# A Mamba and SwiGLU block: u times D by TensorE in PSUM, one product by z on VectorE, waits by block, new beats

**Trace summary.** One profiled execution on the slowest core, in us unless ns is written; L12 is line 12 of the kernel. 1 busy time (PEld: TensorE's weight loads), 2 busy tenths in 40 slices (PEclk: granted clock), 3 DMA queues, 4 the chain that ended last, 5 costly groups with the idle time before them and its releaser, 6 DMA issues.

```text
span 2012.5 us, 32213 instructions
## 1 busy us (share of the span) xinstructions
PE 1704.8 (85%) x9864; PEld 1257.4 (62%) x9864; DVE 1777.2 (88%) x2077; ACT 1611.3 (80%) x2717; POOL 1652.5 (82%) x1620
## 2 busy tenths in 40 slices
PE   7778888988988898788987889888798988888678
PEld 3456566666666576566655666566566755666567
DVE  4889898898989989898898989989898998988985
ACT  5886978879697887978879788787978879788674
POOL 2788797897979888797897979889798887979871
PEclk9989999999999999999999999999999999999889
DMA  7213122141321314122141321214122040311100
GB/s 249 96 43 126 43 95 95 40 139 43 116 74 64 106 43 147 43 95 95 33 147 43 116 74 64 106 43 147 43 95 95 33 146 33 119 63 42 52 22 22
DMA packets 82105, 165.57 MB, mean 82 GB/s; under 512 B 9857, under 2 KB 27521, under 8 KB 81938
## 3 DMA queue, kind: packets, MB, share of 16 engines
q1 hardware_dynamic: 80786, 161.43, 23.0%
q10 hardware_dynamic: 1152, 2.10, 0.3%
HBM read 87.47 MB, written 8.91 MB: 48 GB/s over the span
## 4 chain that ended last, share of the span: by engine, by line
PE 38%; POOL 26%; DVE 14%; issue 10%; ACT 9%; DMA 1%; DVEq 1%; ACTq 0%; SPq 0%; POOLq 0%
POOL dbu L1114 17%; DVE h L1284 9%; PE fill L595 8%; PE fill L586 5%; PE ht_lower L655 5%; PE fill L566 5%; PE ht_upper L655 5%; PE y_upper L679 4%; POOL xr L1125 3%; DVE acc L1296 3%; POOL kb L1104 3%; PE fill L530 2%; POOL delta L290 2%; PE fill L519 2%; ACT kb L901 2%
## 5 line engine op out<-in xcount | busy, mean ns | idle before, releaser
L1114 POOL TENSOR_TENSOR dbu<-du,brep 128x512 f32<-128x512 f32 x1024 | 1328.9, 1322 | 276.7 <-DVE h L1284 240.8
L1284 DVE TENSOR_TENSOR_SCAN h<-da,carry,dbu 128x512 f32<-128x512 f32 x960 | 1197.9, 1273 | 100.8 <-ACT da L974 92.8
L974 ACT ACTIVATE da<-delta,a_s 128x512 f32<-128x512 f32 x960 | 653.1, 688 | 105.3 <-DVE h L1284 104.7
L983 ACT ACTIVATE gt<-ht_upper,ct 128x512 f32<-128x512 f32 x512 | 348.7, 681 | 170.3 <-PE ht_upper L655 167.8
L1296 DVE SCALAR_TENSOR_TENSOR acc<-ht_lower,ct,acc 128x512 f32<-128x512 f32 x480 | 349.8, 729 | 41.0 <-PE ht_lower L655 40.9
L655 PE MATMUL ht_upper<-ident,h 128*128 128x128 f32 x2048 | 323.0, 281 | 61.1 <-DVE h L1284 51.8
L655 PEld LDWEIGHTS ht_upper<-ident,h 128*128 128x128 f32 x2048 | 246.0, 144 | 192.5 <-DVE h L1284 94.7
L655 PE MATMUL ht_lower<-ident,h 128*128 128x128 f32 x2048 | 318.2, 279 | 38.5 <-DVE acc L1296 34.4
L655 PEld LDWEIGHTS ht_lower<-ident,h 128*128 128x128 f32 x2048 | 244.9, 144 | 111.8 <-issue 59.4
L679 PE MATMUL y_upper<-ident,gt 128*128 128x128 f32 x2048 | 313.2, 276 | 1.4 <-ACT gt L983 1.4
L679 PEld LDWEIGHTS y_upper<-ident,gt 128*128 128x128 f32 x2048 | 245.8, 143 | 1.6 <-ACT gt L983 1.6
(11 more groups left out here) (189 smaller groups left out, 1781.9 us busy)
## 6 DMA issues: line engine op xcount, KB each, us to landing
brep<-b_rows SPq DMA_DIRECT2D x127, 512.0 KB, 3.7
xs<-xin SPq DMA_DIRECT2D x242, 256.0 KB, 2.5
xr<-x SPq DMA_DIRECT2D x16, 512.0 KB, 4.2
xt_s<-x_t SPq DMA_DIRECT2D x15, 512.0 KB, 5.0
out<-xr SPq DMA_DIRECT2D x15, 512.0 KB, 3.4
win_s<-w_in SPq DMA_DIRECT2D x2, 512.0 KB, 5.3
h<-xin SPq DMA_DIRECT2D x4, 256.0 KB, 4.9
h<-xin ACTq DMA_DIRECT2D x4, 256.0 KB, 5.6
```

Of the source, the lines that this page charges most:

```text
L974: nc.scalar.activation(dst[:, :], delta[:, par, m, :], ACT.Exp, scale=a_s[:, m, n:n + 1])\
L983: nc.scalar.activation(gt[:, (n * UPPER + k) % GT, :], ht_upper[:, :], ACT.Copy, scale=ct[:, par, k, n:n + 1])\
L1114: nc.gpsimd.tensor_tensor(dbu[:, beat % DBU, :], du[:, par, m, :], brep[:, n // PIECE % 2, n % PIECE, :], ALU.mult).then_inc(dbu_ready, 1)
L1284: nc.vector.tensor_tensor_scan(h[:, n % 2, m, 0:T], da[beat % 2][:, :] if slot is None else da_ahead[:, slot, :], dbu[:, beat % DBU, :], c ...
```

**Timings so far.**

- median of 3 executions: 2014.46 us (2013.94 to 2040.08)
- profiled execution, its own time: 2014.55 us
- its span in the trace: 2012.5 us
- mean granted clock of TensorE: 0.969 of full speed
- PE / DVE / ACT / POOL busy: 85% / 88% / 80% / 82%

**Computes.**

```python
def mamba(x, W_in, conv_w, conv_b, W_x, W_dt, b_dt, A_log, W_out, D):   # D_MODEL 256, D_INNER 512, 16 states
    x_in, res = jnp.split(x @ W_in, 2, axis=-1)
    u = silu(causal_depthwise_conv(x_in, conv_w, conv_b))                # 4 taps
    dt, Bm, Cm = jnp.split(u @ W_x, [16, 32], axis=-1)
    delta = softplus(dt @ W_dt + b_dt)
    A = -jnp.exp(A_log)
    # for each time step and state: h = exp(delta * A) * h + delta * Bm * u ; y = sum over states of h * Cm
    y = selective_scan(u, delta, A, Bm, Cm) + u * D
    return y * silu(res) @ W_out

def swiglu(x, wg, wu, wd):                                               # hidden size 768
    return (silu(x @ wg.T) * (x @ wu.T)) @ wd.T

x = layernorm(x + mamba(x, ...))       # x is 4 x 2048 x 256, float32
x = layernorm(x + swiglu(x, ...))
```

**Modification.** TensorE adds u times D to y in PSUM, as a matmul by a 128x128 matrix with D on its diagonal; VectorE multiplies two blocks at once out of PSUM by z, and GpSimd's products by z and VectorE's multiply-adds by D are gone. TensorE waits for single blocks where it waited for a whole set. All tables of beats are set anew. The tail multiplies straight out of PSUM in the same way.

```diff
-FILL_AT = {"xin0": (0, 1), "xin1": (1, 1), "xin2": (2, 3), "yt0": (5,), "yt1": (6,), "xin3": (6, 6), "conv0": (7,),
-           "o0": (13, 13, 13, 15), "conv1": (14,), "o1": (17, 17, 17, 17), "o2": (17, 18, 18, 18), "conv2": (18,),
-           "o3": (19, 19, 19, 20), "res0": (21, 21), "conv3": (21,), "res1": (24, 26), "res2": (26, 26),
-           "res3": (27, 29), "x1t0": (34,), "x1t1": (34,), "gate0": (34, 34), "gate1": (34, 34), "gate2": (36, 37),
-           "gate3": (38, 38), "gate4": (38, 39), "gate5": (40, 40), "dtb": (40, 41, 41, 42), "up0": (43, 45),
-           "dt0": (44,), "up1": (47, 47), "ct": (47,), "dt1": (48,), "up2": (48, 49), "up3": (50, 50), "dt2": (51,),
-           "up4": (51, 51), "up5": (52, 52), "dt3": (52,), "down0": (53, 54, 54, 54, 54, 55),
-           "down1": (55, 56, 56, 56, 56, 57), "down2": (58, 58, 58, 58, 59, 59), "down3": (61, 62, 62, 63, 63, 63)}
+FILL_AT = {"xin0": (2, 2), "xin1": (2, 2), "xin2": (3, 3), "yt0": (5,), "yt1": (5,), "xin3": (7, 8),
+           "o0": (7, 7, 9, 10), "conv0": (9,), "o1": (13, 13, 13, 13), "conv1": (13,), "o2": (14, 15, 16, 17),
+           "o3": (18, 18, 18, 18), "conv2": (21,), "res0": (22, 22), "res1": (23, 23), "res2": (23, 25),
+           "conv3": (26,), "res3": (27, 29), "x1t0": (28,), "x1t1": (30,), "gate0": (35, 37), "gate1": (37, 37),
+           "gate2": (38, 38), "gate3": (39, 39), "gate4": (39, 40), "gate5": (40, 40), "up0": (42, 44),
+           "dtb": (42, 43, 45, 45), "up1": (45, 45), "ct": (47,), "dt0": (47,), "up2": (48, 48), "up3": (49, 49),
+           "dt1": (50,), "up4": (50, 51), "up5": (52, 52), "dt2": (53,), "down0": (54, 54, 54, 54, 55, 55),
+           "down1": (55, 57, 57, 58, 58, 58), "dt3": (57,), "down2": (59, 59, 59, 60, 61, 62),
+           "down3": (62, 62, 62, 62, 62, 62)}
...
-TURN_AT, WEIGH_AT, ADD_AT, BACK_AT = (4, 4, 5, 6), (5, 7), (5, 7), (8, 9)
+TURN_AT, WEIGH_AT, ADD_AT, BACK_AT = (4, 5, 6, 7), (5, 7), (5, 7), (7, 9)
...
-READ_AT = {"conv0": 15, "conv1": 18, "conv2": 20, "conv3": 26, "ct": 50, "down0": 56, "down1": 59, "down2": 60,
-           "down3": 63, "dt0": 48, "dt1": 50, "dt2": 52, "dt3": 55, "dtb": 45, "gate0": 36, "gate1": 37, "gate2": 39,
-           "gate3": 40, "gate4": 41, "gate5": 42, "o0": 16, "o1": 18, "o2": 19, "o3": 22, "res0": 24, "res1": 27,
-           "res2": 31, "res3": 32, "up0": 46, "up1": 47, "up2": 50, "up3": 50, "up4": 51, "up5": 53, "x1t0": 34,
-           "x1t1": 34, "xin0": 2, "xin1": 6, "xin2": 6, "xin3": 11, "yt0": 6, "yt1": 7}
-
-BEAT = {"gate y": [10, 11, 11, 14], "times u": [53, 54, 55, 61], "x1 low": [35, 35], "mean": [23, 65],
-        "rstd": [24, 65], "shift": [27, 67], "norm": [33, 68], "silu uz": 33, "silu gate": 44,
-        "upper skip": [5, 5, 7, 7]}
+READ_AT = {"conv0": 13, "conv1": 15, "conv2": 22, "conv3": 28, "ct": 47, "down0": 55, "down1": 58, "down2": 63,
+           "down3": 63, "dt0": 49, "dt1": 52, "dt2": 55, "dt3": 59, "dtb": 46, "gate0": 37, "gate1": 38, "gate2": 39,
+           "gate3": 40, "gate4": 41, "gate5": 42, "o0": 11, "o1": 13, "o2": 19, "o3": 19, "res0": 23, "res1": 24,
+           "res2": 27, "res3": 30, "up0": 44, "up1": 45, "up2": 48, "up3": 49, "up4": 51, "up5": 52, "x1t0": 29,
+           "x1t1": 32, "xin0": 2, "xin1": 4, "xin2": 5, "xin3": 10, "yt0": 6, "yt1": 6}
+
+BEAT = {"times u": [52, 57, 61, 63], "x1 low": [33, 33], "mean": [21, 65], "rstd": [21, 65], "shift": [23, 75],
+        "norm": [24, 83], "silu uz": 35, "silu gate": 43, "y upper": [5, 5]}
...
             def turn_sum(c, name, par, pair):
 
+                wait_bank(c + 1, name)
+                for k in range(2):
+                    skip(fill_bank(name), par, 2 * pair + k, slice(HALF, T), k == 0)
                 pe.wait_ge(acc_done, (c + 1) * NSUM)
-                wait_bank(c + 1, name)
                 for k in range(2):
                     for t in range(LOWER):
                         m = 2 * pair + k
-                        mm = nc.tensor.transpose(fill_bank(name)[:, k * HALF + t * P:k * HALF + (t + 1) * P],
-                                                 acc[:, par, t, m * P:(m + 1) * P], ident[:, :])
+                        mm = turn_onto(fill_bank(name)[:, k * HALF + t * P:k * HALF + (t + 1) * P],
+                                       acc[:, par, t, m * P:(m + 1) * P], k == 1 and t == LOWER - 1)
                 mm.then_inc(kp_ready, 1)
 
+            def turn_onto(dst, block, last):
+                return nc.tensor.matmul(dst, lhsT=block, rhs=ident[:, :], is_transpose=True, start=False, stop=last,
+                                        skip_group_check=True)
+
+            def skip(bank, par, m, times, begins):
+
+                nc.tensor.matmul(bank[:, m % 2 * HALF:(m % 2 + 1) * HALF], diag_d[:, m, :], u[:, par, m, times],
+                                 start=begins, stop=False, skip_group_check=True)
...
             def out_proj(c, name, t, m):
+
+                pe.wait_ge(upper_done if t < UPPER else lower_done, c * DP + m // 2 + 1)
                 if m == 0:
-                    pe.wait_ge(y_ready, (c + 1) * DB)
                     wait_bank(c + 1, name)
...
             def turn_x1(c, name, par, k):
-                pe.wait_ge(x1_ready, (c + 1) * TT)
                 wait_bank(c + 1, name)
                 for t in range(TT):
+                    pe.wait_ge(x1_ready, c * TT + t + 1)
                     mm = nc.tensor.transpose(fill_bank(name)[:, t * P:(t + 1) * P],
...
             def hidden(c, name, w, n, k):
 
                 if k == 0:
-                    pe.wait_ge(high_ready, (c + 1) * KK)
-                    pe.wait_ge(low_ready, (c + 1) * KK)
                     wait_bank(c + 1, name)
+                if n == 0:
+                    pe.wait_ge(high_ready, c * KK + k + 1)
+                    pe.wait_ge(low_ready, c * KK + k + 1)
...
             def down(c, name, t, n):
+                if t == 0:
+                    pe.wait_ge(hid_ready, c * HB + n + 1)
                 if n == 0:
-                    pe.wait_ge(hid_ready, (c + 1) * HB)
...
                 mm.then_inc(gt_back, 1)
+                if k == 0 and 0 < n <= DB:
+                    skip(y_upper[(n - 1) // 2], par, n - 1, slice(0, HALF), False)
...
+            for m in range(DB):
+                nc.gpsimd.tensor_scalar(diag_d[:, m, :], ident[:, :], d_s[:, m:m + 1], None, ALU.mult).then_inc(diag_ready, 1)
...
-                nc.gpsimd.tensor_tensor(kb[:, m, :], kb[:, m, :], z[:, par, m, :], ALU.mult).then_inc(y_ready, 1)
...
-            def skip(par, m, times, y, done):
-                nc.vector.scalar_tensor_tensor(out=kb[:, m, times], in0=u[:, par, m, times], scalar=d_s[:, m:m + 1],
-                                               in1=y[:, (m % 2) * HALF:(m % 2 + 1) * HALF], op0=ALU.mult, op1=ALU.add)\
-                    .then_inc(done, 1)
+            def gate_y(par, pair, times, y, done):
+
+                blocks = slice(2 * pair, 2 * pair + 2)
+                nc.vector.tensor_tensor(kb[:, blocks, times], y.rearrange("p (m t) -> p m t", m=2),
+                                        z[:, par, blocks, times], ALU.mult).then_inc(done, 1)
 
             def back(c, par, beat):
-                for m in tiles_due("upper skip", beat):
+                for pair in tiles_due("y upper", beat):
+
+                    dve.wait_ge(z_ready, max(c + 1, 2))
                     dve.wait_ge(gt_back, (c + 1) * NUP)
-                    skip(par, m, slice(0, HALF), y_upper[m // 2], upper_done)
+                    gate_y(par, pair, slice(0, HALF), y_upper[pair], upper_done)
                 for name in due(K_FILLS, beat):
                     n, m = K_AT[name], int(name[-1])
                     if name[:2] == "yt":
-                        for m in range(2 * m, 2 * m + 2):
-                            dve.wait_ge(kp_ready, c * NK + n + 1)
-                            skip(par, m, slice(HALF, T), fill_bank(name), skip_done)
+                        dve.wait_ge(kp_ready, c * NK + n + 1)
+                        gate_y(par, m, slice(HALF, T), fill_bank(name), lower_done)
...
-                for blocks, y in tail_sum(t):
-                    nc.vector.tensor_tensor(kb[:, blocks, tile(t)], y, u[:, LPAR, blocks, tile(t)], ALU.add)\
-                        .then_inc(y_sum, 1)
-                dve.wait_ge(y_sum, 2 * t + 2 if t < UPPER else UPPER + t + 1)
-                nc.vector.tensor_tensor(kb[:, 0:DB, tile(t)], kb[:, 0:DB, tile(t)], z[:, LPAR, :, tile(t)], ALU.mult)\
-                    .then_inc(y_tile, 1)
...
+                    for j, y in enumerate(y_upper):
+                        blocks = slice(2 * j, 2 * j + 2)
+                        mul = nc.vector.tensor_tensor(kb[:, blocks, tile(t)], y.rearrange("p (m t) -> p m t", m=2)[:, :, tile(t)],
+                                                      z[:, LPAR, blocks, tile(t)], ALU.mult)
+                else:
+                    wait_tail(dve, f"y{t}")
```

(3 more changed lines are left out.)

**Predicted.** No engine was full, VectorE nearest, its idle time left to win. 1.1 + 0.3 + 1.0 = 2.4 us a chunk, 36 us over 15 chunks, plus 1.5 us in the tail, took 2014.5 to 1977 us, range 1945 to 2010.

**After the run.** Change in run time: -6.2%.

The changed kernel takes 1897.62 us (median of 4 executions, 1893.33 to 1897.69), the kernel before 2015.36 us beside it: ratio 0.938, 95% interval 0.931 to 0.946. That is 118 us less, and outside the range of the prediction.

The account below looks back on a forecast made before the run.

Parts of the forecast that it names:

- VectorE's exchange of operations: On VectorE, eight 128x256 operations (3.8 us a chunk) give way to four of 128x512 (2.7 us): net 1.1 us less.
- The four products taken off GpSimd: GpSimd loses four products of 1285 ns, 5.1 us a chunk; counted as 0.3 us because VectorE is nearly full there.
- TensorE's eight matmuls: TensorE gains eight matmuls of 256 columns, 3.1 us a chunk, at beats 5 to 23; counted as covered by gaps.
- The 388 ns: Time of the out projection on TensorE, from which the eight added matmuls were priced at 3.1 us a chunk.
- The gaps: TensorE's free time at beats 5 to 23, busy 7.30 us of 10, taken to cover the added matmuls.
- VectorE's idle time: Waits before ht_lower's sums and the up products, 4.9 us a chunk together, shortened by block waits and earlier beats: 1 us.
- The waits for da are not touched: VectorE's waits for da were expected to stay as they were, with no gain counted.
- 1.5 us less in the tail: The tail after the loop loses additions, counted as 1.5 us less once.
- Waits block by block: TensorE waiting for single blocks, with the earlier beats, was to shorten VectorE's idle time by 1 us a chunk together.

**Why the prediction was wrong.**

The prediction was 1977 us, 37 us less than before; the kernel gained 118 us.

**The main cause.** The new tables of beats, together with the operations that allow them, took away waits. VectorE, the fullest engine, was idle for 235.3 us before and 149.5 after; these 86 us are the greater part of the 117 us gained in the traces. Neither part does it alone: with the new operations and the old beats the kernel took 2008.6 us, with the new beats and the old operations 2007.4 us, with both 1897.6 us.

**Half of it is the tables' alone.** Beats 32 to 63 of a chunk take 65.1 us before and 60.8 after, 64 us in 15 chunks; with the old operations and the new beats they take 61.0 us, with the new operations and the old beats 64.9 us. The clearest place is ScalarE's silu stretch. In one chunk of the kernel before, ScalarE's timeline (start, length, what) shows it:

```profile
1059.78 1.28 ACT L1057 ACT_TABLE_LOAD   x1
1061.08 1.92 ACT L873 ACTIVATE u<-u 128x2048 f32<-128x2048 f32 x1
1062.89 0.58 ACT L823 ACTIVATE kb<-fill 128x512 f16<-128x512 f32 x1
1063.50 0.63 ACT L823 ACTIVATE x1t<-kb 128x512 fp32r<-128x512 f16 x1
1064.04 0.58 ACT L823 ACTIVATE kb<-fill 128x512 f16<-128x512 f32 x1
1064.65 0.63 ACT L823 ACTIVATE x1t<-kb 128x512 fp32r<-128x512 f16 x1
1065.19 1.89 ACT L877 ACTIVATE z<-z 128x2048 f32<-128x2048 f32 x1
1067.10 1.28 ACT L1068 ACT_TABLE_LOAD   x1
```

and TensorE meanwhile:

```profile
1066.88 3.57 PE L586 MATMUL fill<-x1t,wg_s 128*128 128x512 f32 x8 [4.53 <-DVE x1t L1214]
```

The same stretch of the changed kernel:

```profile
1006.66 1.28 ACT L1082 ACT_TABLE_LOAD   x1
1007.96 1.91 ACT L898 ACTIVATE u<-u 128x2048 f32<-128x2048 f32 x1
1009.77 1.89 ACT L902 ACTIVATE z<-z 128x2048 f32<-128x2048 f32 x1
1011.68 1.28 ACT L1093 ACT_TABLE_LOAD   x1
```

The cuts of x1 stood inside the stretch, which took 8.6 us and takes 6.3 now, and TensorE stood 4.53 us for what came out of them; now they are placed at beats 29 and 32, three beats and more ahead, and TensorE has gate projections to work in the stretch. With the cuts put back between the two silu, and the gates up to a beat later, the changed kernel took 1938.3 us: 41 us of the 64 hang on that place. Part of them is TensorE's granted clock, which with the cuts put back is at half (1.2 GHz) for 10.2 us a chunk around TensorE's stand and in the changed kernel for 3.4 us. In the kernel before it is 3.4 and 6.8 us in turn from chunk to chunk, and the second halves with 6.8 us are 1.0 us longer (65.6 against 64.6 us). That prices the clock's part in the gain of the second half at some 0.5 us a chunk, an estimate.

The Trainium skill, "ScalarE: Activation LUTs", section What ACT_TABLE_LOAD costs, gives about 1283 ns for the load and about 1380 ns more for a drain at each switch to another set. The trace has 1.28 us for the load, but the neighbours follow within 0.02 us, so no drain shows here and the measurement decides.

**The other half needs operations and tables.** Beats 0 to 31 take 56.1 us before and 52.6 after. With the new beats and the old operations they take 60.0 us: the out projection, now at beat 7, stands 74.3 us in 15 chunks for GpSimd's products, which themselves wait for VectorE's multiply-adds. In the same beats TensorE's clock is at half for 7.4 us a chunk, and not at all in the changed kernel. With the new operations but the out projection back at beats 13 to 20, and convolutions and first norm late with it, they take 56.6 us, and the kernel 1970.7 us. So the product moved to VectorE pays by being ready early. Its rate may help, which no run shows by itself: 674 ns for a 128x512 product out of PSUM on VectorE, 1285 ns on GpSimd. The Trainium skill, "GPSIMD Engine Reference", section Elementwise — side-by-side cycle accounting, gives a ratio of 1.96 for an addition of 2048 elements a partition instead of 512; the 1.91 here agrees.

**Step by step.**
- VectorE's exchange of operations, forecast at 1.1 us less a chunk: right; 51.4 us became 37.9 us, 0.9 us in each of 15 chunks. Not forecast were 18.9 us less of the scans themselves (1311.3 to 1292.4 us), which go with the tables.
- The four products taken off GpSimd, forecast at 0.3 us a chunk as time: right, if anything too much. With four equal products put back on GpSimd in each chunk, whose result nobody reads, the kernel took 1897.6 us, unchanged. They stood at beats 10 to 14; at beats 6 and 7 that is not tested. What was missed is that these products were a link between y and the out projection: with the new beats and the old operations TensorE stands 74.3 us for them in 15 chunks.
- TensorE's eight matmuls, forecast at 3.1 us a chunk and covered: priced too low. The 388 ns are those of one record of the trace, and each matmul has two (480 records for 240 matmuls of the out projection, 0.51 us of busy time each). The rows of the changed kernel sum to 69 us, 4.6 us a chunk:

```profile
L574 PE MATMUL y_upper<-u,diag_d 128*128 128x256 f32 x128 | 38.2, 380 | 0.0
L574 PE MATMUL fill<-u,diag_d 128*128 128x256 f32 x120 | 30.9, 380 | 0.0
```

  The gaps were judged by one stretch, 1020 to 1030 us, with TensorE busy 7.30 us of 10; from 1030 to 1043 us it was busy all 13 us, and over beats 12 to 23 of a chunk 20.8 of 22.3 us on average. That the matmuls are covered no run shows by itself; with them and the old beats the kernel took 2008.6 us, no more than before.
- VectorE's idle time, forecast to shrink by 1 us a chunk: this step failed. It shrank by 86 us, 5.7 us in each of 15 chunks. The forecast named both waits that went (for ht_lower, 41.0 to 8.7 us, and before the up products, 37.5 to 4.2 us), and gave the change a fifth of them, 1 of 4.9 us, without following any to its source. TensorE's largest wait in the kernel before, 67.9 us before the gate projection, 4.5 us a chunk, was left out:

```profile
PE fill L586 <- DVE x1t L1214: 67.9, 15, 4.6
```

  The diff moved its source, the cuts of x1, from beat 34, inside the silu stretch, to 29 and 32, ahead of one at 35. In the changed kernel this wait is gone; with the new operations and the old beats it is still 59.4 us.
- "The waits for da are not touched": nearly right, 92.8 to 81.1 us.
- 1.5 us less in the tail: did not come. From the start of the last scan to the end it is 46.1 us before and 46.4 after.
- Waits block by block, counted among the means: worth 4 us in all. With waits for whole sets the kernel took 1901.7 us.

**What stays open.** Whether the second half's gain could be had in the kernel before by itself: the attempt took 2196.9 us, and in its trace TensorE stands up to 4.9 us for a ScalarE instruction behind the silu of gate, which the old order of transposes sets there. The 36 us that the operations are worth with a late out projection (2006.3 against 1970.7 us) are not split among the products, the multiply-adds and the waits. Nor is what TensorE's clock costs measured apart from the stands that come with it.

**What to carry to other kernels.**

When a diff sets a schedule anew, read it as a list of moves: for each large wait in the trace, look up whether its source moved, and in front of which fixed stretch (here a table switch of 6 to 9 us in which ScalarE serves nobody else). An engine that is not full can still hold a schedule by the latency of its link; test that by putting its work back without the dependence, and by putting the dependence back alone. And time each part of the loop for each variant: the new beats with the old operations took 2007 us in all, as if without effect, while the halves showed 4 us a chunk won and 4 us lost.

**What the runs showed that was not expected.**

A share of the chain of waits says little of what an engine costs: with 71 us more work on GpSimd its share rose from 11% to 44% and the time did not move (1897.6 us both). And a table of beats is fragile: the kernel before with the beats behind 27 set anew (silu of u and z 2 beats later, silu of gate one earlier) and the transposes left where they were took 2196.9 us, 9% more. In these traces TensorE's time at half clock comes around its longest stands and outlasts them: with the cuts of x1 put back TensorE stood 2.95 us, and in that chunk its clock was at half for 10.2 us, 5.9 us of which came after the stand.
